# A new order of the first block, GpSimd for one centring, other places for squares, and other planner durations in a transformer layer

## What was changed

In the first block the fourth key head's means move from ahead of the second half of the third key head to behind the table scalings, the column and the means; the two R units now stand between the two halves of the third key head. The last of the four CV operations moves from VectorE to GpSimd, with a semaphore of its own. The squares of x of the second block go to eight places in qy2 in place of the six in sq, sq_a and sq_b; four are listed after value unit 3 and eight after value unit 4, where before six were listed after unit 4, behind a forced end of all key pairs; that forced end now follows the X unit, whose matmuls are broken by 6, 5 and 5 value matmuls after steps 3, 7 and 11 in place of 8 and 8 after 4 and 9. The tables of the second block are fetched after the last x tile of the first block in place of after the eighth. The planner's durations change: 1.2 in place of 0.6 us between a pair's square and its sum, a rope 2.3 for 2.15, layer-norm items 5.0 us apart for 4.0, the copy of y 0.5 for 0.65, 0.6 us more after HL, and 8 in place of 9 spare matmuls in the quota. In the feed-forward part one load of the next tokens is issued one place earlier.

```diff
@@ -38,7 +38,9 @@
 NP = HC // NG // 2
 Y2 = 7
 YC_ACT = (0, 1, 2)
-BREAKS = {4: 8, 9: 8}
+BREAKS = {3: 6, 7: 5, 11: 5}
+SQUARES = {3: 4, 4: 8}
+CV_POOL = 3
 DOWN = (5, 0, 4, 1, 7, 2, 6, 3)
 
 
@@ -137,6 +139,7 @@
 
 MMT = 0.2157
 NSQ = 6
+NSQ1 = 8
 COST = {"X": 20, "M": 1, "C": 1, "R": 1}
 COPY_SEM = {"A": "cw", "X": "ms", "M": "xe", "C": "ce", "R": "tb", "K": "rp", "Q": "rp", "V": "vv", "O": "oa"}
 
@@ -244,12 +247,12 @@
         key(0, 0, kp[0], (4, 5))
         key(0, 1, kp[1], (2, 3))
         self.k2_unit = unit("K", 0, 2, 0, kp[2], 6)
-        self.a_unit.append(unit("A", 0, 3, 0, kp[3], 1))
+        scales(0, (0, 1))
         unit("K", 0, 2, 1, kp[2], 7)
         pair("K", 0, 2)
-        scales(0, (0, 1))
         column(0, 0)
         means(0, (1, None))
+        self.a_unit.append(unit("A", 0, 3, 0, kp[3], 1))
         self.a_unit.append(unit("A", 0, 4, 0, None, 0))
         unit("K", 0, 3, 0, kp[3], 4)
         unit("K", 0, 3, 1, kp[3], 5)
@@ -438,7 +441,7 @@
     def pair_chain(self, p, ready):
         def sq():
             self.add("SQ", p)
-            due = self.act(ready, 1.1) + 0.6
+            due = self.act(ready, 1.1) + 1.2
             self.push(due, ("rs", p), rs)
 
         def rs():
@@ -539,7 +542,7 @@
             if un.num % 2 == 0 and p >= 2:
                 self.force_pair(p - 2)
             self.add("ROPE", u)
-            self.free[u] = self.dve(t, 2.15)
+            self.free[u] = self.dve(t, 2.3)
             self.add("ADD", u)
             due = self.pool(self.tv, 1.5)
             if un.num % 2:
@@ -643,7 +646,7 @@
                             self.add("FP", i)
                 return fn
             for dk in range(DK):
-                self.push(ready + 4.0 * dk, ("ln", dk), ln(dk))
+                self.push(ready + 5.0 * dk, ("ln", dk), ln(dk))
             return
 
         def cn(dk):
@@ -808,7 +811,7 @@
         if hd < (NS - 1) * NH:
             self.add("YC", hd)
             if hd // NH in YC_ACT:
-                self.act(self.t, 0.65)
+                self.act(self.t, 0.5)
             else:
                 self.dve(self.t, 0.7)
 
@@ -844,7 +847,7 @@
             self.sums_done.add(st.hd)
         if st.final and st.j:
             self.add("HL", st.hd)
-            self.push(self.dve(self.t, 1.5), ("sel", st.hd), sel)
+            self.push(self.dve(self.t, 1.5) + 0.6, ("sel", st.hd), sel)
         elif st.final:
             self.push(self.t, ("sel", st.hd), sel)
 
@@ -902,19 +905,18 @@
         k2 = self.k2_unit
         self.add("MM", k2, 0, DK)
         self.t += DK * MMT
-        one(self.a_unit[3])
         self.flush()
-        self.add("MM", k2 + 2, 0, DK)
-        self.t += DK * MMT
         for name in ("var", "rst", "shl"):
             self.force((name, 0))
-        self.after_unit(self.a_unit[3])
-        for u in (k2 + 3, k2 + 4):
+        for u in (k2 + 1, k2 + 2):
             self.add("MM", u, 0, DK)
             self.after_unit(u)
-        for u in (k2 + 5, k2 + 6):
+        self.add("MM", k2 + 3, 0, DK)
+        self.t += DK * MMT
+        for u in (k2 + 4, k2 + 5):
             self.add("MM", u, 0, DK)
             self.after_unit(u)
+        one(self.a_unit[3])
         self.tv = max(self.tv, self.t + 2.6)
         a4, k3, v0 = self.a_unit[4], k2 + 8, self.v_unit[0, 0]
 
@@ -923,7 +925,7 @@
             self.t += DK * MMT
 
         whole(a4)
-        for u in (x0 + 1, x0 + 2, x0 + 3, a4):
+        for u in (x0 + 1, x0 + 2, self.a_unit[3], x0 + 3, a4):
             self.after_unit(u)
         whole(k3)
         self.force(("sq", 0))
@@ -936,7 +938,7 @@
         self.force(("sq", 1))
         whole(v0 + 1)
         self.after_unit(v0 + 1)
-        self.after_unit(k2 + 2)
+        self.after_unit(k2 + 3)
         self.add("MM", v0 + 2, 0, 8)
         self.force(("rs", 1))
         self.add("MM", v0 + 2, 8, DK)
@@ -946,12 +948,13 @@
         self.after_unit(k3 + 1)
         self.limit = self.window_end[0]
         self.pos = v0 + 3
-        while self.pos < self.v_unit[0, 5]:
-            self.fill(8, True)
-        self.force_pair(self.pairs_seen - 1)
-        self.sx[1] = NSQ
-        for dk in range(NSQ):
-            self.square(1, dk)
+        self.sx[1] = 0
+        for m in (3, 4):
+            while self.pos <= self.v_unit[0, m]:
+                self.fill(8, True)
+            while self.sx[1] < SQUARES[m]:
+                self.square(1, self.sx[1])
+                self.sx[1] += 1
         x1 = self.x_unit[1]
 
         self.fill(DK * (self.v_unit[0, 6] - self.pos) - self.mm, True)
@@ -965,6 +968,7 @@
                 self.fill(min(BREAKS[dk], DK * (x1 - self.pos) - self.mm), True)
         self.fill(DK * (x1 - self.pos) - self.mm, True)
         self.pos = x1 + 1
+        self.force_pair(self.pairs_seen - 1)
         self.after_unit(x1)
 
         while self.pos <= self.q_unit[1, LEAD]:
@@ -991,7 +995,7 @@
                 quota = self.left()
             if window in range(NS) and n < stop:
                 spare = (stop - n) // (4 * (window + 1) - 1 if window else 3)
-                base = int(round(max(0, self.left() - 9 * spare) / float(stop - n)))
+                base = int(round(max(0, self.left() - 8 * spare) / float(stop - n)))
                 quota = max(base, min(self.need(n), 10))
             self.fill(min(quota, 24), n + 1 >= stop)
             if self.pos >= self.limit:
@@ -1174,6 +1178,7 @@
         d_x0 = [sem(f"d_x0{i}") for i in range(DK)]
         v_cw = sem("v_cw")
         v_cv = sem("v_cv")
+        p_cv = sem("p_cv")
         a_av = sem("a_av")
         v_sx = sem("v_sx")
         v_sh = sem("v_sh")
@@ -1237,7 +1242,10 @@
                 all_pairs_before[un.u] = seen
         q01 = plan.q_unit[1, NH - 1]
 
-        def square_place(dk):
+        def square_place(g, dk):
+            if g == 1:
+                s = dk % NSQ1
+                return qy2[:, s * 1024:s * 1024 + 1024]
             s = dk % NSQ
             return (sq, sq_a, sq_b)[s // 2][:, (s % 2) * 1024:(s % 2) * 1024 + 1024]
 
@@ -1370,7 +1378,7 @@
                 elif dk % 4 == 0:
                     e.wait_ge(d_x[un.g][dk // 4], 64 * x_turn[un.g])
                 e.wait_ge(*square_made(un.g, dk))
-                at, s = dk * 1024, square_place(dk)
+                at, s = dk * 1024, square_place(un.g, dk)
                 x = xgs[un.g]
                 moving = (x[:, at:at + 512], x[:, at + 512:at + 1024], s[:, 0:512], s[:, 512:1024])
                 for i in range(4):
@@ -1409,7 +1417,10 @@
                         if un.kind == "A" and un.a == NKV and dk % 4 == 0:
                             e.wait_ge(d_va[dk // 4], 16)
                         if un.kind == "V" and un.g == 0 and un.a == 0 and dk % 4 == 0:
-                            e.wait_ge(v_cv, dk // 4 + 1)
+                            if dk // 4 == CV_POOL:
+                                e.wait_ge(p_cv, 1)
+                            else:
+                                e.wait_ge(v_cv, dk // 4 + 1)
                         if un.kind == "O":
                             e.wait_ge(v_ym, NH * un.g + dk + 1)
                         lhsT, rhs = part(un, dk)
@@ -1552,12 +1563,11 @@
                         e.wait_ge(d_x0[dk], 16)
                     else:
                         e.wait_ge(d_x[g][dk // 4], 64 * x_turn[g])
-                        if dk == 0:
-                            e.wait_ge(v_rm, all_pairs_before[plan.x_unit[g]])
-                    if dk >= NSQ:
-                        e.wait_ge(t_xc, (DK - 1) * g + dk - NSQ + 1)
+                    places = NSQ1 if g == 1 else NSQ
+                    if dk >= places:
+                        e.wait_ge(t_xc, (DK - 1) * g + dk - places + 1)
                     at = dk * 1024
-                    e.activation(square_place(dk), xgs[g][:, at:at + 1024], AF.Square).then_inc(a_sx, 1)
+                    e.activation(square_place(g, dk), xgs[g][:, at:at + 1024], AF.Square).then_inc(a_sx, 1)
                 elif it[0] == "XS":
                     un = units[it[1]]
                     e.wait_ge(t_un, un.u + 1)
@@ -1730,7 +1740,7 @@
                     cols = A(w, 0, [[2048, 128], [128, DK], [1, 128]])
                     tt(cols, cols, A(ps, un.bank * 512, [[4096, 128], [0, DK], [1, 128]]),
                        ALU.subtract).then_inc(v_cw, 1)
-                elif it[0] == "CV":
+                elif it[0] == "CV" and it[1] != CV_POOL:
                     q = it[1]
                     e.wait_ge(a_av, 1)
                     w = A(qy2, 8192 + q * 2048, [[2 * 8192, 128], [512, 4], [1, 512]])
@@ -1738,12 +1748,13 @@
                 elif it[0] == "SQX" and square_made(it[1], it[2])[0] is v_sx:
                     g, dk = it[1], it[2]
                     e.wait_ge(d_x[g][dk // 4], 64 * x_turn[g])
-                    if dk < 2:
+                    if g > 1 and dk < 2:
                         e.wait_ge(v_rm, all_pairs_before[plan.x_unit[g]])
-                    if dk >= NSQ:
```

(17 more changed lines are left out.)

## What the kernel has to compute

```python
def layernorm(x):   # per token, eps 1e-5
    return (x - mean(x)) / sqrt(var(x) + eps)

def attn(x, wq, wk, wv, wo):
    q = (x @ wq).reshape(b, t, 16, 128)
    k = (x @ wk).reshape(b, t, 4, 128)
    v = (x @ wv).reshape(b, t, 4, 128)
    q, k = rms_norm(rope(q, cos, sin)), rms_norm(rope(k, cos, sin))
    k, v: each head serves four query heads
    s = where(causal, q @ k.T / sqrt(128), -10000)
    return (softmax(s) @ v).reshape(b, t, 2048) @ wo

def ffn(x, w_gate, w_up, w_down):
    return (silu(x @ w_gate.T) * (x @ w_up.T)) @ w_down.T

x = x + attn(layernorm(x), wq, wk, wv, wo)
x = x + ffn(layernorm(x), w_gate, w_up, w_down)
```

## The kernel as it stood

| what | value |
|---|---|
| time, median of 3 runs | 3698.98 us (3697.0 to 3699.89) |
| the profiled execution's own time | 3695.5 us |
| its span, slowest core (core 4) | 3694.0 us |
| spans of the eight cores | 3685.5 to 3694.0 us |
| granted TensorE clock, mean by core | 0.997 to 0.999 |
| TensorE matmul busy | 3612.4 us, 98% of the span |
| VectorE busy | 2199.9 us, 60% |
| ScalarE busy | 1371.6 us, 37% |
| GpSimd busy | 1185.4 us, 32% |
| chain that ended last: TensorE, issue, ScalarE, VectorE, DMA | 92%, 2%, 2%, 2%, 1% |

### Profiler output for the unedited kernel

How to read it: one execution, slowest core, us unless ns; L and a number is a source line. 1 busy time by engine, 2 the same in 40 slices (tenths; PEclk the granted TensorE clock), 3 DMA queues, 4 the chain that set the end, 5 groups by cost and what they waited for, 6 DMA issues and landing times.

```text
span 3694.0 us, 56640 instructions; the slowest of 8 cores (3685.5 to 3694.0 us)
## 1 busy us (share of the span) xinstructions
PE 3612.4 (98%) x18042; PEld 1637.6 (44%) x18396; DVE 2199.9 (60%) x2938; ACT 1371.6 (37%) x1860; POOL 1185.4 (32%) x1222
## 2 busy tenths in 40 slices
PE   7999999999999999999999999999999999999999
PEld 3344444444444444444444444444444444444444
DVE  4676646353535247757756756766665665665665
ACT  3367566666778813213213212212222221221221
POOL 3133013111300013353353344344344344334334
PEclk8999999999999999999999999999999999999999
DMA  9135944651531377585576576579466456457456
GB/s 161 35 52 108 230 89 87 156 113 29 101 89 58 81 186 147 105 171 96 98 157 117 103 153 122 102 172 228 82 133 138 83 123 146 85 104 164 87 95 180
DMA packets 167401, 440.05 MB, mean 119 GB/s; under 512 B 15056, under 2 KB 35664, under 8 KB 166864
## 3 DMA queue, kind: packets, MB, share of 16 engines
q0 software_dynamic: 96032, 297.83, 46.2%
q1 hardware_dynamic: 71088, 138.57, 11.1%
HBM read 637.67 MB, written 71.30 MB: 192 GB/s over the span
## 4 chain that ended last, share of the span: by engine, by line
PE 92%; issue 2%; ACT 2%; DVE 2%; DMA 1%; POOL 0%; DVEq 0%; ACTq 0%; SPq 0%; POOLq 0%
PE ps L2004 61%; PE ps L1419 16%; PE ps L1430 6%; PE ps L1471 6%; PE ps L1484 2%; ACT probs L1524 1%; DMA xa<-xg 1%; DMA outT<-fs 1%; PE ps L1448 1%; PE ps L1377 0%; PE ps L1507 0%; PE ps L1491 0%; ACT lnq L2085 0%; DVE hl L1637 0%; ACT rinv L1545 0%
## 5 line engine op out<-in xcount | busy, mean ns | idle before, releaser
L1524 ACT ACTIVATE probs<-ps 128x1024 bf16<-128x1024 f32 (+1 forms) x576 | 537.0, 948 | 246.8 <-PE ps L1430 233.6
L2093 ACT ACTIVATE m<-ps 128x512 f32<-128x512 f32 x192 | 114.6, 597 | 1087.5 <-PE ps L2004 1087.5
L2004 PE MATMUL ps<-xa,scomb 128*128 128x512 bf16 x2010 | 480.8, 379 | 2.0
L2004 PE MATMUL ps<-xa,raw 128*128 128x512 bf16 x2001 | 478.1, 379 | 3.4 <-issue 0.6
L2004 PE MATMUL ps<-gt,raw 128*128 128x512 bf16 x2009 | 461.2, 379 | 3.7 <-DVE fr L2224 1.7
L2004 PE MATMUL ps<-xt,raw 128*128 128x512 bf16 x2011 | 461.0, 379 | 3.5 <-ACT fs L2116 1.5
L1966 POOL TENSOR_TENSOR m<-m,m 128x512 f32<-128x512 f32 x192 | 265.7, 1384 | 524.1 <-ACT m L2104 524.1
L2004 PE MATMUL ps<-gt,scomb 128*128 128x512 bf16 x1503 | 349.0, 379 | 1.8
L1430 PE MATMUL ps<-qy,kT 128*128 128x512 bf16 (+4 forms) x1228 | 311.6, 341 | 13.6 <-ACT probs L1524 7.0
L1471 PE MATMUL ps<-probs,vT 128*128 128x512 bf16 (+6 forms) x1253 | 316.6, 341 | 5.7 <-ACT yc L1532 1.9
L2004 PEld LDWEIGHTS ps<-gt,raw 128*128 128x128 bf16 x2048 | 200.3, 98 | 243.6 <-issue 2.2
(11 more groups left out here) (194 smaller groups left out, 4316.8 us busy)
## 6 DMA issues: line engine op xcount, KB each, us to landing
raw<-wg POOLq DMA_DIRECT2D x128, 512.0 KB, 7.2
raw<-wu POOLq DMA_DIRECT2D x128, 512.0 KB, 7.0
raw<-wd POOLq DMA_DIRECT2D x128, 512.0 KB, 8.2
fs<-scr_o SPq DMA_DIRECT2D x64, 512.0 KB, 10.5
ring<-wq POOLq DMA_DIRECT2D x48, 512.0 KB, 5.2
ring<-scr_wo POOLq DMA_DIRECT2D x48, 512.0 KB, 4.9
scr_o<-fs SPq DMA_DIRECT2D x48, 512.0 KB, 10.5
op<-xo SPq DMA_DIRECT2D x64, 256.0 KB, 7.0
```

The costliest lines, as they stand in the source:

```text
L1524: e.activation(probs[t][:, 0:st.ncol], ps[:, (k % 2) * 1024:(k % 2) * 1024 + st.ncol], AF.Exp, scale=SCALE).then_inc(a_ex, 1)
L2004: mm = e.matmul(bank(x), weights(k, m, i), moving(kind, m, i), start=m in (1, 2, 3) and i == 0, stop=i == 7, skip_group_check=m > 3)
L2093: e.activation(m3[:, :], bank(x), AF.Copy).then_inc(a_sn, 1)
```

## On the chip

The changed kernel takes 3692.32 us, the median of 19 runs, against 3699.89 us for the kernel before in 19 runs beside it. The profiled execution took 3692.32 us and its slowest core 3690.8 us.

What follows compares the result with a forecast made beforehand. TensorE, busy 98% of the span, was taken as the bound; only its waits and low clock could be had. Tables 2.5, centring 1.5, squares 5 sum to 9 us, less about 1: 3691.0 us, range 3685 to 3698.

Steps and rivals of the forecast that it cites:

- The attention windows are replanned by the new durations: Attention windows, where TensorE is idle 11 us of 600: replanning by the new durations gives 0, give or take 3 us.
- The tables: First block, third key pair: table scalings spread under a key half of 3.4 us; net gain 2 to 3 us.
- the forecast's own danger: New wait near 52 us lowers the clock (3 us); with windows 5 us worse the time is 3699 us.
- The centring: Before the second value unit: one centring on GpSimd brings it some 4 us forward; TensorE idle there 1 to 2 us.
- The squares: Second block's squares, around 102 to 108 us: own places, no forced key pair ahead, remove waits and low clock; 5 us.
- its three terms: Wait at 102.4 us, 1.65 us; like waits around it, 2.5 us; low clock of 104 to 108 us, about 1.5 us.

## Review

### Why the time was forecast well and its source was not

**The main cause of the outcome** is the planner's assumed time between VectorE's split of a head's row sums (HL) and the matmul that spreads them (SEL), raised by 0.6 us. TensorE takes its items in order; with the old value SEL reached it before its operand was ready, and its weight loads stood idle 16.9 us over 48 heads, which by the starts of the matmuls cost 9.5 us. With the change the two are 0.7 and 0.5 us, and the stretch from the first to the last exponential fell from 1090.7 to 1081.7 us. This one number alone, in the kernel before, made it faster by 0.22% (interval 0.06 to 0.38%) and shortened the stretch by 6.0 us; the changed kernel with only this number put back had the stretch at 1091.2 us. The changed kernel with all six old durations took 1.0007 times the time of before (0.9993 to 1.002).

**The forecast time**, 3691.0 us, met 3692.32 us. By the cores' medians in the two profiles the kernel gained 10 us where 8 were forecast. But of the 10, the first block gave 1.3 and the attention windows 9.0 (2.2 and 8.1 for the same work), where the forecast had 8 and 0.

**The step that failed first: "The attention windows are replanned by the new durations ... I put this at 0, give or take 3 us."** It took TensorE's visible idle time, 11 us of 600, as all that was to be had, and asked what replanning might do on average. It should have asked which instruction each changed duration places, and whether that instruction waits for the operation named. The profile before had the answer: on core 5 TensorE's weight loads idled ahead of SEL on 32 of 48 occasions, 16.9 us in all, in the summary by instruction. The idle time ahead of the matmuls shows only 2.2 us of it: at one head on core 1 the matmul idled 0.27 us and its weight load 0.73, and 0.56 us were lost.

**The tables.** The forecast had the scalings of the rotary tables spread under half a key head's matmuls and saved 2 to 3 us. That is right by itself: with the tables fetched where they were before, the stretch from the spread statistics to the values' means fell from 14.1 to 11.3 us. What failed is that it read past the later fetch. The tables are 1 MB among the x tiles; fetched behind the last x tile they let the statistics be ready 3.4 us earlier (48.3 against 51.7 us) and landed 6.7 us after VectorE wanted them, so that the same stretch took 19.0 us. TensorE (core 5) waited 4.0 us and ran at the 0.50 clock from 56 to 64 us: the forecast's own danger, a wait that lowers the clock, came true by another wait than the one it feared.

**The centring.** The forecast let one of the four operations that take the values' means from the weight go to GpSimd, and counted 1 to 2 us of TensorE's idle time saved. The remaining three took 10.6 us where the four had taken 8.9: one VectorE operation beside GpSimd's took 6.2 us where it takes 2.3 alone (the summary of the line on core 5, shortest, median and longest in ns):

```profile
L1747 DVE TENSOR_TENSOR qy<-qy,yc x3: 2279/2293/6185, 67.4 to 75.7; 128x2048 bf16<-128x2048 bf16 x3
```

On core 5 the first of the three, started 0.04 us before GpSimd's, kept its 2.3 us; GpSimd's ended 3.9 us behind it, and the second one of VectorE only 2.2 us behind that, as if they ran in turn. With all four on VectorE again the stretch from the values' means to the first exponential was 2.9 us shorter. The Trainium skill, SBUF — State Buffer, section "Who interferes with whom", says that a VectorE instruction with two inputs in SBUF contends with a GpSimd instruction that reads SBUF; both read qy and yc in SBUF here, and the trace agrees. Had the forecast taken this, the term would have had the other sign.

**The squares.** The forecast gave own places for the squares of the second block, with no forced key pair ahead of them, 5 us (its three terms, 1.65, 2.5 and 1.5, add to 5.65). With the centring all on VectorE, the stretch from the values' means to the first exponential is 135.7 us against 140.9 before: 5.2 us, with four matmuls more in it. On core 5 the waits of 1.9, 1.7, 0.3 and 0.3 us are gone, 4.2 us in all. The low clock from 104 to 108 us is gone too; the forecast read it on core 4 (0.60), and only four of the eight cores had it. This step held, though no run changed the squares alone.

**The sum.** Parts of the forecast that were right are worth 8 us (2.8 and 5.2), and the two that were read wrongly took most of it back (3.8 and 2.9), so that the first exponential came 1.3 us earlier. It comes 1.4 us apart in the kernel before and in that with only the duration after HL, and 2.2 us apart in the changed kernel and in that without this duration, though each two share their first block, so 1.3 is not told from nothing. That the forecast number came out is luck: an unseen gain of 9 us stood in for one that was cancelled.

**What stays open.** Why the value after HL is worth 9.5 us of the windows in the changed kernel and 6.0 in the one before (10.6 and 7.4 us of the span, by medians over at least five executions). The matmuls' starts account for 9.7 and 8.4 us of it. The windows of single cores differ by 5 us and more in one execution, so that part of the rest may be scatter; the other five durations were tried only together with the one after HL, and the two parts of the first block that cost time were not put back together.

### What to carry to other kernels

Where a planner orders an in-order queue, list for each instruction that waits on another engine how many microseconds before its start the operand was ready: a large share at 0.1 us means the planner's time is too short, and adding half a microsecond there can be worth more than a new order of the prologue. Read the waits of weight loads as well as of matmuls, for a wait named issue can be one for an operand, and take what it costs from the distance between the starts of matmuls. Moving one of several operations to a second engine pays only if the two do not slow each other, and moving a load out of another's way only if its own reader can wait.

### What the runs showed of the hardware

Two engines beside each other: a 128x2048 bf16 subtraction with both inputs in SBUF took 2.28 us on VectorE alone. On core 5 of the changed kernel VectorE began one at 67.41 us, GpSimd the same at 67.45, and VectorE the next at 69.62; they took 2.29, 6.20 and 6.18 us and ended at 69.70, 73.65 and 75.80 us, so that the ends lie 3.95 and 2.15 us apart, as if the operations ran in turn. All eight cores show one VectorE operation of 6.2 us beside GpSimd's.

The granted clock (core 5): TensorE waited 4.0 us for the scalings, until 56.38 us, and the clock was 0.84 in the stretch of 52 to 56 us and 0.50 from 56 to 64 us, in which further waits of 0.8 and 0.9 us fell. With the tables early, TensorE was idle 0.9 us in the stretch of 52 to 56 us and 1.1 us in that of 56 to 60 us, and the clock stayed at 1.00 through both and to 64 us; the 16 matmuls of the values' means then took 3.62 us in place of 5.55.

Two table loads of 512 KB issued at 40.5 and 40.8 us, behind all x tiles of the first block, landed 9.7 and 13.9 us later, with the DMA engines busy throughout (share 1.04, 206 GB/s from 40.5 to 54.7 us).

Matmuls of 512 columns start 0.216 us apart at full pace and are drawn 0.38 us long, so that a wait of less than 0.16 us between two of them leaves no idle time in the profile.
